# Convolution chain on one core: loads, splits and aggregations moved across the stage borders

### What does this kernel compute?

```python
def layer0(x):                                  # x: (64, 1024, 14, 14)
    out = relu(bn(conv(x, w1, b1, 1, 0), g1, be1))
    out = relu(bn(conv(out, w2, b2, 1, 1), g2, be2))
    out = bn(conv(out, w3, b3, 1, 0), g3, be3)
    return relu(x + softplus(residual_scale)[0] * out)

def layer1(x):                                  # per group: 9*16 -> 128 -> 16
    per_g = perceive(x)                         # (64, 64 groups, 9*16, 14, 14)
    hdn = relu(einsum("bmchw,mdc->bmdhw", per_g, w1) + b1)
    dx = einsum("bmdhw,mcd->bmchw", hdn, w2) + b2
    return x + dx
```

### Which lines change?

- `conv1`: the first chunk's weights and inputs are loaded, split and multiplied in quarters instead of halves, the second chunk's inputs in halves instead of whole. The softplus of the residual scale is computed after the first two chunks. One of the two aggregations moves ahead of the last product's end.
- `conv2`: ScalarE rounds the summed weights (halving them in the same instruction), VectorE subtracts; the order of weight work is new. GpSimd forms each row sum in two operations (one for each 128 channels) and waits for the relu piece of that half only.
- `conv3`: `x` and `y` windows of the first two steps of `layer1` and its first pass's weights are loaded during this stage, into `y0`, the half of `conv2`'s output whose chunks have been read; VectorE splits those weights during chunks 21 to 26. Seven of eight aggregations move among the last chunk's statistics. The wait for the last stores moves into `layer1`. The residual scale is multiplied into `g3` and `be3` here.
- `layer1`: its first loads, weight splits and two scalings are gone; TensorE's first products of a step wait for `lo_done`, and the wait for GpSimd's copies stands ahead of the third.

The core of the diff:

```diff
+FIRST = tuple(slice(k, k + 2) for k in range(0, KT, 2))
+SECOND = (slice(0, KT // 2), slice(KT // 2, KT))
...
+        y0 = ctx.enter_context(nc.sbuf_tensor("y0", [P, T], F32))
+        early = Early(nc, ctx, y0)
...
-            y = mid.enter_context(nc.sbuf_tensor("y", [P, MT, T], F32))
+            y = (y0, mid.enter_context(nc.sbuf_tensor("y1", [P, T], F32)))
...
-            conv3(nc, w3, y, stats, mv, tmp, coef, pv, y3_t)
+            early.take_weights(nc, ctx)
+            conv3(nc, w3, y, stats, mv, tmp, coef, pv, sp, early, x_t, y3_t, wmain, wrest)
...
+class Early:
...
+        self.x_win, self.y_win = of_win(y0[:, 0:win]), of_win(y0[:, win:2 * win])
...
+        self.h = y0[:, 2 * win:2 * win + HB * COLS].rearrange("p (b n) -> p b n", b=HB)
+        self.h_raw = y0[:, 2 * win:2 * win + (WPP + RESTS) * P].rearrange("p (k m) -> p k m", m=P)
+        self.win_in = [sem(f"d_win_in{s}") for s in range(2)]
+        self.w_raw_in, self.w_step = sem("d_w_raw_in"), sem("d_w_step")
+        self.stored = [sem(f"c_stored{s}") for s in range(2)]
...
+    def take_weights(self, nc, ctx):
+        self.w_hi, self.w_lo = ([ctx.enter_context(nc.sbuf_tensor(f"d_w_{name}0", [P, WPP + RESTS, P], F32R,
+                                                                  side="right"))] for name in ("hi", "lo"))
+
+
+def split_weights(nc, dve, early, p, n, raw, loads):
+
+    part, low = divmod(n, 2)
+    _, k, size = PARTS[part]
+    hi, lo = (w[p % 2][:, k:k + size, :] for w in (early.w_hi, early.w_lo))
+    if low:
+        dve.wait_ge(early.w_step, 6 * p + n)
+        ins = nc.vector.tensor_tensor(lo, raw, hi.bitcast(F32), ALU.subtract)
+    else:
+        dve.wait_ge(early.w_raw_in, 16 * loads)
+        ins = nc.vector.tensor_copy(hi, raw)
+    ins.then_inc(early.w_step, 1)
...
-    if by is not None:
-        then(nc.vector.tensor_scalar(scale, scale, by, None, ALU.mult))
-        then(nc.vector.tensor_scalar(shift, shift, by, None, ALU.mult))
...
-            for h, half in enumerate(halves):
-                sync.dma_start(w_f[:, half, :], w1.rearrange("(t p) m -> p t m", p=P)[:, half, :])\
-                    .then_inc(first_in[h], 16)
-                sync.dma_start(x_f[:, 0, half, :], x_t[:, half, 0:COLS]).then_inc(first_in[h], 16)
...
+            for q, part in enumerate(FIRST):
+                sync.dma_start(w_f[:, part, :], w1.rearrange("(t p) m -> p t m", p=P)[:, part, :])\
+                    .then_inc(first_in[q], 16)
+                sync.dma_start(x_f[:, 0, part, :], x_t[:, part, 0:COLS]).then_inc(first_in[q], 16)
+            for q, part in enumerate(SECOND):
+                sync.dma_start(x_f[:, 1, part, :], x_t[:, part, COLS:2 * COLS]).then_inc(second_in[q], 16)
             sync.dma_start(par[:, :], params).then_inc(par_in, 16)
 
-            def body(i, last):
+            def body(i, done, last):
...
+            for q, part in enumerate(FIRST):
+                dve.wait_ge(first_in[q], 2 * 16)
+                split(nc, dve, w_hi[:, part, :], w_lo[:, part, :], w_f[:, part, :], w_split, 2 * q)
+                dve.wait_ge(hi_done, q + 1)
+                nc.vector.tensor_tensor(x_lo[:, 0, part, :], x_f[:, 0, part, :], x_hi[:, 0, part, :].bitcast(F32),
                                         ALU.subtract).then_inc(lo_done, 1)
...
+            for q, part in enumerate(SECOND):
+                dve.wait_ge(hi_done, len(FIRST) + q + 1)
+                nc.vector.tensor_tensor(x_lo[:, 1, part, :], x_f[:, 1, part, :], x_hi[:, 1, part, :].bitcast(F32),
                                         ALU.subtract).then_inc(lo_done, 1)
...
+                        if last and s == 1 and m < MT - 1:
+                            ins.then_inc(tail, 1)
+                            dve.wait_ge(tail, m + 1)
+                            nc.vector.bn_aggr(mv[:, m, :], stats[:, m, :, :].rearrange("p a b -> p (a b)"))
...
+            for q, part in enumerate(FIRST):
+                pe.wait_ge(w_split, 2 * q + 2)
+                pe.wait_ge(lo_done, q + 1)
+                products(0, range(KT)[part], q == 0, q == len(FIRST) - 1)
+            for q, part in enumerate(SECOND):
+                pe.wait_ge(lo_done, len(FIRST) + q + 1)
+                products(1, range(KT)[part], q == 0, q == len(SECOND) - 1)
...
             for u in range(units):
-                pool.wait_ge(z_done, min(u + 2, units))
                 for f, (a, b, op) in enumerate(((0, 2, ALU.subtract), (1, 2, ALU.add), (2, 1, ALU.subtract),
                                                 (1, 3, ALU.subtract))):
                     if u or f:
                         pool.wait_ge(lo_done, u * 4 + f)
-                    nc.gpsimd.tensor_tensor(v_f[:, :, :, :], both(u, a - 1), both(u, b - 1), op).then_inc(v_done, 1)
+                    for k in range(MT):
+                        pool.wait_ge(z_done, MT * min(u + 2, units) if f == 3 else MT * u + k + 1)
+                        nc.gpsimd.tensor_tensor(v_f[:, k, :, :], both(u, a - 1, k), both(u, b - 1, k), op)\
+                            .then_inc(v_done, 1)
...
 
+            def round_w(f, k, count):
+
+                act.wait_ge(w_step, count)
+                nc.scalar.activation(w_hi[:, k, f, :, :], w_sum(f, k), ACT.Copy, scale=0.5).then_inc(w_round, 1)
+
             relu(0)
+            hi(0, 0)
+            round_w(1, 0, 6)
+            round_w(1, 1, 8)
+            hi(0, 1)
+            round_w(2, 0, 11)
+            round_w(2, 1, 12)
             relu(1)
-            for f in range(4):
-                hi(0, f)
+            hi(0, 2)
+            hi(0, 3)
...
-            step = 0
-            for m in range(MT):
-                nc.vector.bn_aggr(mv[:, m, :], stats[:, m, :, :].rearrange("p a b -> p (a b)")).then_inc(bn_step, 1)
-                step += 1
+            nc.vector.bn_aggr(mv[:, MT - 1, :], stats[:, MT - 1, :, :].rearrange("p a b -> p (a b)")).then_inc(bn_step, 1)
+            step = 1
...
+            def add_outer(k):
+                then(nc.vector.tensor_tensor(w_f[k][:, 0, :, :], w_f[k][:, 0, :, :], w_f[k][:, 2, :, :], ALU.add))
+
+            def with_middle(f, k):
+                then(nc.vector.tensor_tensor(w_sum(f, k), w_f[k][:, 0, :, :], w_f[k][:, 1, :, :],
+                                             ALU.add if f == 1 else ALU.subtract))
+
+            def low_w(f, k):
+                dve.wait_ge(w_round, 2 * (f - 1) + k + 1)
+                then(nc.vector.scalar_tensor_tensor(w_lo[:, k, f, :, :], w_sum(f, k), 0.5,
+                                                    w_hi[:, k, f, :, :].bitcast(F32), op0=ALU.mult, op1=ALU.subtract))
+
             for k in range(MT):
                 dve.wait_ge(w_in0[k], 16)
                 split_w(0, k, 0)
+            dve.wait_ge(w_in[0], 16)
+            add_outer(0)
             lo(0, 0)
+            with_middle(1, 0)
+            dve.wait_ge(w_in[1], 16)
+            add_outer(1)
+            with_middle(1, 1)
             for k in range(MT):
-                g0, g1, g2 = (w_f[k][:, g, :, :] for g in range(3))
-                dve.wait_ge(w_in[k], 16)
+                low_w(1, k)
+            lo(0, 1)
+            for k in range(MT):
+                with_middle(2, k)
+            for k in range(MT):
+                low_w(2, k)
+            lo(0, 2)
+            for k in range(MT):
                 split_w(3, k, 2)
-                then(nc.vector.tensor_tensor(g0, g0, g2, ALU.add))
-                then(nc.vector.tensor_scalar(g0, g0, 0.5, None, ALU.mult))
-                then(nc.vector.scalar_tensor_tensor(g2, g1, 0.5, g0, op0=ALU.mult, op1=ALU.add))
-                then(nc.vector.scalar_tensor_tensor(g0, g1, -0.5, g0, op0=ALU.mult, op1=ALU.add))
-                split_w(1, k, 2)
-                lo(0, 1 + k)
-            for k in range(MT):
-                split_w(2, k, 0)
             lo(0, 3)
...
-            ready = (2 * MT, 4 * MT + 8 * MT - 2 * MT, 12 * MT, 12 * MT)
+            ready = (4, 10, 14, 18)
...
-            over_bodies(sync, body)
-            for s in range(2):
-                sync.wait_ge(stored[s], BODIES * 16)
+            def load_window(u):
+                for dst, a in ((early.x_win, x_t), (early.y_win, y3_t)):
+                    sync.dma_start(dst[:, u, :, :], a[:, 0:WT, u * COLS:(u + 1) * COLS]).then_inc(early.win_in[u], 16)
+
+            for n in range(CHUNKS):
+                sync.wait_ge(y_done, (n + 1) * KT)
+                sync.dma_start(y3_t[:, :, n * COLS:(n + 1) * COLS], y3s[:, n % 2, :, :]).then_inc(stored[n % 2], 16)
+                if n == 14:
+                    sync.wait_ge(z_done, 12 * MT)
+                    for u in range(2):
+                        sync.wait_ge(stored[u], 16)
+                    load_window(0)
+                if n == 16:
+                    load_window(1)
+                if n == 19:
+                    sync.wait_ge(z_done, 18 * MT)
+                    sync.dma_start(early.h_raw[:, 0:WPP, :], wmain.rearrange("p (k m) -> p k m", m=P)[:, 0:WPP, :])\
```

(178 more changed lines are left out.)

65 lines of the change are left out of this document (35 added, 30 removed).

### What does the profiler show before the change?

One profiled execution on the slowest core, in us unless ns is written; L12 is line 12 of the kernel. 1 busy time (PEld: TensorE's weight loads), 2 busy tenths in 40 slices (PEclk: granted clock), 3 DMA queues, 4 the chain that ended last, 5 costly groups with the idle time before them and its releaser, 6 DMA issues.

```text
span 2888.6 us, 57920 instructions
## 1 busy us (share of the span) xinstructions
PE 2799.5 (97%) x22960; PEld 2333.5 (81%) x22960; DVE 1948.6 (67%) x2920; ACT 1477.4 (51%) x2445; POOL 628.4 (22%) x521
## 2 busy tenths in 40 slices
PE   8999699999899949999999999999999999999999
PEld 7999699999799947787878777787878777777777
DVE  5454633332655568887877877777887777777775
ACT  4443222221566635656555565656555555555554
POOL 0000323222000022232322222232322222232221
PEclk9999899999999979999999999999999999999999
DMA  6553000000355465554555555455555555555552
GB/s 219 190 191 127 33 1 1 1 1 1 117 191 190 178 211 193 168 181 163 176 167 180 184 168 178 163 182 173 182 171 170 173 168 179 162 174 165 170 176 72
DMA packets 250405, 425.20 MB, mean 147 GB/s; under 512 B 17080, under 2 KB 247480, under 8 KB 250040
## 3 DMA queue, kind: packets, MB, share of 16 engines
q1 hardware_dynamic: 250168, 421.93, 43.9%
HBM read 319.09 MB, written 102.78 MB: 146 GB/s over the span
## 4 chain that ended last, share of the span: by engine, by line
PE 63%; DMA 0%; DVE 0%; POOL 0%; issue 0%; SPq 0%; DVEq 0%; POOLq 0%
PE d_bank L1057 36%; PE d_bank L1127 13%; PE d_bank L1046 12%; PE d_bank L1070 3%; DMA d_y_win<-y_spill 0%; POOL d_v L871 0%; DVE d_w_lo L982 0%; DVE d_y_win L942 0%; DVE d_v L949 0%; DVE d_w_hi L985 0%; SPq L782 0%; SPq L822 0%; SPq L821 0%; DVE d_res L970 0%; DVEq L701 0%
## 5 line engine op out<-in xcount | busy, mean ns | idle before, releaser
L1057 PE MATMUL d_bank<-d_v,d_w_hi 128*128 128x448 f32 x3360 | 989.2, 370 | 0.0
L908 ACT ACTIVATE d_h<-d_bank,par 128x448 f32<-128x448 f32 (+1 forms) x1008 | 560.2, 591 | 528.9 <-PE d_bank L1046 276.7
L1004 DVE TENSOR_SCALAR d_h<-d_bank,par 128x448 f32<-128x448 f32 x896 | 580.4, 679 | 353.4 <-PE d_bank L1057 213.3
L871 POOL CAST d_v<-d_v 64x896 fp32r<-64x896 f32 x448 | 502.1, 1121 | 1310.2 <-ACT d_x_win L892 1271.1
L1057 PEld LDWEIGHTS d_bank<-d_v,d_w_hi 128*128 128x128 f32 x3360 | 630.8, 188 | 89.5 <-issue 34.8
L1057 PE MATMUL d_bank<-d_v,d_w_lo 128*128 128x448 f32 x1680 | 615.8, 367 | 0.0
L1046 PE MATMUL d_bank<-d_v,d_w_hi 32*128 32x448 f32 x3584 | 333.3, 402 | 37.1 <-POOL d_v L871 37.1
L1127 PE MATMUL d_bank<-d_h,d_w_out 128*32 128x224 f32 x7168 | 364.3, 355 | 1.9
L1057 PEld LDWEIGHTS d_bank<-d_v,d_w_lo 128*128 128x128 f32 x1680 | 315.8, 188 | 26.2
L1127 PEld LDWEIGHTS d_bank<-d_h,d_w_out 128*32 128x32 f32 x7168 | 210.7, 109 | 150.1 <-ACT d_h L908 69.5
L942 DVE SCALAR_TENSOR_TENSOR d_y_win<-d_y_win,coef,d_x_win 128x448 f32<-128x448 f32 x336 | 291.4, 894 | 12.6 <-DMA d_y_win<-y_spill 12.6
(11 more groups left out here) (107 smaller groups left out, 3268.4 us busy)
## 6 DMA issues: line engine op xcount, KB each, us to landing
d_x_win<-x_dram SPq DMA_DIRECT2D x84, 672.0 KB, 5.2
d_y_win<-y_spill SPq DMA_DIRECT2D x84, 672.0 KB, 6.5
y_spill<-c_y SPq DMA_DIRECT2D x28, 1792.0 KB, 6.2
d_x_res<-xr_dram SPq DMA_DIRECT2D x112, 448.0 KB, 6.1
out_dram<-d_res SPq DMA_DIRECT2D x224, 224.0 KB, 2.0
a_x<-x_dram SPq DMA_DIRECT2D x27, 1792.0 KB, 7.0
d_y_res<-y_spill SPq DMA_DIRECT2D x112, 112.0 KB
d_x_win<-x_dram SPq DMA_DIRECT2D x28, 448.0 KB, 3.7
```

What stands on the lines that cost most here:

```text
L871: nc.gpsimd.tensor_copy(two_rows_of_tiles(ring[half], WT, 2, r), two_rows_of_tiles(ring[half], tile, 2, r)).then_inc(mix_done, 1)
L908: nc.scalar.activation(h[:, n % HB, cols], hid(pos // OCT, k % OCT)[:, cols], ACT.Relu, bias=pv("hid_b")[:, k:k + 1]).then_inc(h_act, 1)
L1004: nc.vector.tensor_scalar(h[:, n % HB, :], hid(pos // OCT, k % OCT), pv("hid_b")[:, k:k + 1], 0.0, ALU.add, ALU.max).then_inc(h_dve, 1)
L1057: ins = nc.tensor.matmul(hid(o, j), w[p % 2][:, o * OCT + j, :], two_rows(side, tile, r + dr, NB + NB * dc), start=o == 1 and n == 0, stop ...
```

### What were the times without the change?

| what | value |
|---|---|
| device time, median of 3 runs (lowest to highest) | 2880.95 us (2880.83 to 2885.84) |
| profiled execution: its own time, its span | 2890.4 us, 2888.6 us |
| TensorE matmul (PE) busy | 2799.5 us, 97% of the span |
| VectorE (DVE), ScalarE (ACT), GpSimd (POOL) busy | 1948.6, 1477.4, 628.4 us |
| HBM traffic over the span | 146 GB/s |

### What did the forecast say?

TensorE was taken to bound the kernel, busy for 2799.5 of 2888.6 us; gains of 4.5 (start), 12 (second convolution) and 19 us (last border) summed to 36 us, giving 2845 us, range 2836 to 2858.

### Faster or slower?

Faster: a run takes 1.0% less time than it did.

The changed kernel takes 2852.85 us (median of four runs, 2851.69 to 2858.56) against 2881.26 us for the kernel before in the same runs: 28.4 us less. The ratio is 0.990 with a 95% interval of 0.9888 to 0.9913, or 25 to 32 us. The span of the profiled execution falls from 2888.6 to 2856.8 us.

A forecast was written before the change was run, and what follows sets the result against it.

The forecast's parts named there:

- four waits of TensorE: At the start and stage borders: the change acts on waits of 37.1 + 14.5 + 11.5 + 7.7 = 70.8 us.
- The last border: Border into the last stage: hidden aggregations, early loads and splits, dropped scalings save 19 us of the 37.1 us wait.
- The second convolution: Border into it: first matmul about 4 us sooner through earlier GpSimd start, 7.7 us weight wait ends; sum 12 us.
- The start: First convolution: quarter loads bring the first matmul an estimated 4 us earlier, halving the second chunk holds that; 4.5 us.
- The feared slowdown: Second convolution: half-size GpSimd operations costing 2.07 us each starve TensorE 0.4 us per product, 45 us, giving 2890; slower 0.02.

### Why the kernel became faster, and by less than forecast

**Main cause.** TensorE bounds the kernel, and the time came from its waits at the start and at two stage borders. The largest part is the border into the last stage: from the third convolution's last product to the second step's full products (its matmuls over all 128 rows) it took 57.15 us before and 40.44 after. With the early loads and weight splits alone undone it took 52.33 us, and the kernel's time stood at 0.9938 (0.9922 to 0.9955) of the time before in place of 0.990 (0.9888 to 0.9913); with the aggregations alone undone, 44.51 us. So the early loads and splits are worth 11.9 us there, the hidden aggregations 4.1; two executions with this border unchanged differ by 1.9. Next come 9.4 us around the second convolution, 5.6 of them from the new order of its weight work, and 2.9 at the start in this pair of profiles.

**The direction and the bound: right.** The prediction put the gain into four waits of TensorE and held that work added inside the third convolution meets slack. That stage took 279.85 us after 279.28, and from its fifth chunk to the last product, where the added loads, splits and most of the moved aggregations lie, 237.87 us in both profiles. The time it gave, 2845 us with a range of 2836 to 2858, contains 2852.85, but its sum of 36 us (35.5 before rounding) was too large: 28.4 us were measured.

**The last border: the mechanism of the wait right, the term 2.3 us too large because the first step was left out (19 forecast, 16.7 kept).** The wait itself shrank by 21.0 us, more than forecast. But the first step then took 23.97 us instead of 19.68, for which the forecast had no term. Ahead of the fourth 128x448 product TensorE now waits 0.8 us for GpSimd's copies (each sum takes three such products, and the code has this wait ahead of the second sum, `j == 2` in the order 0, 2, 4, not of the third), and it was still at its low clock (start, us, instruction):

```profile
1028.97 0.57 PE L1139 MATMUL d_bank<-d_v,d_w_hi 128*128 128x448 f32 x1
1030.34 0.74 PE L1139 MATMUL d_bank<-d_v,d_w_hi 128*128 128x448 f32 x1 [0.79 <-POOL d_v L968]
...
1034.24 0.48 PE L1139 MATMUL d_bank<-d_v,d_w_lo 128*128 128x448 f32 x1
...
1034.97 0.37 PE L1139 MATMUL d_bank<-d_v,d_w_lo 128*128 128x448 f32 x1
```

Up to 1034.24 a 128x448 product comes every 0.37 us at a granted clock of 0.50 (1.2 GHz), after that every 0.2: 8.7 us at the low level of the clock, where before it was 4.2. In the three profiles that have this 0.8 us wait the low level lasted 8.4 to 9.4 us from the first product, in the four without it 3.5 to 4.2. The granted clock of the first step, before and after (start:end, us, PE busy, PEld, DVE, ACT, POOL, PEclk, ...):

```profile
1058.30:1077.97 19.67, 19.62 (x185) 15.82 (x185) 15.24 (x24) 11.83 (x21) 4.49 (x4) 0.89 0.58 180
```

```profile
1025.50:1049.48 23.98, 22.03 (x185) 16.73 (x185) 15.09 (x24) 11.47 (x21) 8.68 (x9) 0.81 0.74 221
```

It is 0.89 and 0.81. The Trainium skill (TensorE: Matmul & The Clock Gate, Part 1, "What's actually happening") says that the throttled clock is the default state and activity releases it; the trace agrees: after 16.1 us without a product the clock stood at 0.50, and it rose behind products. With the wait for the copies back ahead of all products the first product came 4.9 us later, but the low level ended 25.2 us after the third convolution's last product, as it did in the changed kernel. So the early start bought ten 128x448 products at the slow pace, some 2 us at 0.2 us each (an estimate from the rows above). The second step came 1.9 us later without it, a difference that two executions with this border unchanged show as well.

**The second convolution: the mechanism right, the term too large (12 forecast, 9.4 kept).** The 7.7 us wait for the weights of the second of the four products (f = 1) did go; with the old order put back it was 8.3 us. But a wait of 2.3 us appeared one unit later, when TensorE needs the banks that VectorE empties behind its part of the row sums. The first product was to come 4 us sooner and came 2.3 sooner. GpSimd did start 3.5 us earlier after the last product of the stage before (6.6 instead of 10.2 us), then two steps of the chain grew. Its pair of operations took 2.54 us instead of 2.07, and VectorE's weight splits, now beside it, took longer, with one more addition (L485) ahead of the row-sum split (L468). VectorE, and ScalarE's rounding, in the changed kernel:

```profile
295.36 1.38 DVE L480 CAST b_w_hi<-b_w_f 128x768 fp32r<-128x768 f32 x1
296.77 1.76 DVE L481 TENSOR_TENSOR b_w_lo<-b_w_f,b_w_hi 128x768 fp32r<-128x768 f32 x1
297.76 0.95 ACT L429 ACTIVATE b_v_hi<-b_v 128x896 fp32r<-128x896 f32 x1 [1.70 <-POOL b_v L413]
298.57 0.96 DVE L485 TENSOR_TENSOR b_w_f<-b_w_f 128x768 f32<-128x768 f32 x1
299.57 1.09 DVE L468 TENSOR_TENSOR b_v_lo<-b_v,b_v_hi 128x896 fp32r<-128x896 f32 x1
```

and the same cast and subtraction in the kernel before, with GpSimd idle, then a later one:

```profile
298.72 0.56 DVE L418 CAST b_w_hi<-b_w_f 128x768 fp32r<-128x768 f32 x1
299.31 0.96 DVE L419 TENSOR_TENSOR b_w_lo<-b_w_f,b_w_hi 128x768 fp32r<-128x768 f32 x1
...
306.36 2.76 DVE L419 TENSOR_TENSOR b_w_lo<-b_w_f,b_w_hi 128x768 fp32r<-128x768 f32 x1
```

0.56 us became 1.38, 0.96 became 1.76. GpSimd's pair ran from 295.18 to 297.72. In the kernel before, the same subtraction (L419) took 2.76 us where GpSimd's next operation (305.94, 2.36 us) lay beside it. ScalarE had the rounded input ready at 298.7, and VectorE reached it at 299.57. The Trainium skill (GPSIMD Engine Reference, section 1, Specifications) lists GpSimd's SBUF interfaces as shared with VectorE; these rows agree.

**The start: mechanism right, 4.5 forecast, 2.9 kept in this pair of profiles.** The first product came 3.7 us earlier (11.55 to 7.82); the first convolution then took 0.8 us longer, all of it in its first four chunks (the other 24 took 237.87 us in both). That part scatters: the four further profiles with the same code at the start had the first product at 7.24 to 7.37 us and the fifth chunk 3.8 to 4.9 us earlier than the kernel before. So it is not shown that this term was too large.

**The feared slowdown did not come.** Two half-size GpSimd operations took 2.27 us as a pair in the undisturbed part of the second convolution, where one whole one had taken 2.13, and TensorE has no wait there. The 45 us forecast for this case were too many besides: two operations of 2.07 us and the 2.25 us to the next pair make 6.4 us (an estimate), while TensorE has 7.4 us for each of the stage's 56 row sums (415.41 us).

**What stays open.** The terms above sum to 28.4 us with the 0.6 lost in the third convolution. The profiled executions differ by 31.8, because 3.0 us come from 110 of the last stage's 112 steps, 16.20 instead of 16.25 us each in the first pass; 1.3 us of it lie in that pass and 1.3 in the third. Putting TensorE's wait back left them at 16.20, so that wait isn't the cause; where the weights lie in memory was not tried. No run undid the quarters at the start, GpSimd's halves, the earlier aggregation behind the first convolution or the dropped scalings alone, so the share of each of these is argued from the rows and not shown. The timed interval, 25 to 32 us, holds both sums.

### What carries over to other kernels?

Loads and splits that a stage needs first can be done in the stage before, in buffers that it has already read; here that was worth 11.9 of the 16.7 us gained at the border. Price a border to the point where the old pace is reached again, not to the first product: starting TensorE 4.9 us earlier into a further wait brought the next step only 1.9 us forward. When an engine is released earlier, look at what then runs beside it: VectorE's splits took about twice as long beside GpSimd.

### What did the runs show of the hardware?

The same unchanged products of the third convolution came 970 times in 200 us in one execution and 989 times in another, at a granted clock of 1.00 in both: 206 and 202 ns apart, 4 to 5 us over a stage. In all seven profiles the first and the third convolution took 237.87 or 233.27 us (to 0.01 us) from the first product of the fifth chunk to the last product, with nothing between, and the second 351.16 every time. A difference of 4 to 5 us is more than several of the effects studied here, which is why they are read from the borders in the traces and not from the medians.
